# GpSimd forms the start of the residual sum, with the gated offsets, in the joint stage of experts and attention across batches

## The edit

TensorE's transposes of the gates and its products with `offset`, ScalarE's copy of the transposed gates, and VectorE's `begin` and `add_offsets` go. GpSimd forms `x + idle_all + sum over e of gate[e] * offset_all[e]` for the next unit in nine instructions of 128x512 elements, in `begin(t + 1)`, between `root2(t - 2)` and `weigh_values(t - 1)` of its list. VectorE's first `add_out` of a unit reads that sum (`start_r`) in place of `r`. One product at the stage's start spreads the four offsets over all partitions.

```diff
@@ fills_of_A, fills_of_V
-                    at = {1: ("xT", t + 1), 3: ("cT", t - 2), 6: ("y1T", t - 1), 12: ("gT", t + 1)}
+                    at = {1: ("xT", t + 1), 3: ("cT", t - 2), 6: ("y1T", t - 1)}
...
-                fills += [("offsets", t)] if valid(t) else []
@@ gpsimd
-            pool.wait_ge(consts, 16 * len(loads))
+
+            def begin(t):
+
+                own = start_r[:, t % 2]
+                pool.wait_ge(gates_ready, t + 1)
+                pool.wait_ge(x_loaded[t % 3], 16 * (t // 3 + 1))
+                if t == 0:
+                    pool.wait_ge(V.free.sem, taken_from_V("offset_all"))
+                if t >= 2:
+                    pool.wait_ge(O.free.sem, taken_from_O(t - 2, 0))
+                steps.link(pool.tensor_tensor(own, x[:, t % 3], spread(idle_all[:], 1, S), ALU.add))
+                for e in range(E):
+                    steps.link(pool.tensor_tensor(gated[:, e % 2], spread(gates[:, t % 2, :, e], 2, P),
+                                                  spread(offset_all[:, e, :], 1, S), ALU.mult))
+                    ins = pool.tensor_tensor(own, own, gated[:, e % 2], ALU.add)
+                    if e + 1 < E:
+                        steps.link(ins)
+                ins.then_inc(began, 1)
...
+            begin(0)
             for t in range(UNITS + 2):
                 if valid(t - 1):
                     root1(t - 1)
@@
                 if valid(t - 2):
                     root2(t - 2)
+                if valid(t + 1):
+                    begin(t + 1)
                 if valid(t - 1):
                     weigh_values(t - 1)
@@ scalar
-            def take_gT(t):
-                act.wait_ge(A.full.sem, A.to_take(0))
-                bank = A.take()
-                act.activation(gT[:, t % 2, :], bank[0:E, :], ACT.Copy).then_inc(A.free.sem, 1)
@@ vector
-            def begin(t):
-                dve.wait_ge(x_loaded[t % 3], 16 * (t // 3 + 1))
-                after(dve, y1_ready, t)
-                dve.tensor_tensor(r[:], x[:, t % 3], spread(idle_all[:], 1, S), ALU.add).then_inc(began, 1)
-
             def add_out(t, e):
...
+                    after(dve, y1_ready, t)
...
+                held = start_r[:, t % 2] if e == 0 else r
                 for s in range(S):
                     ins = dve.scalar_tensor_tensor(r[:, s, :], bank[:, s * P:(s + 1) * P], gates[:, t % 2, s, e:e + 1],
-                                                   r[:, s, :], ALU.mult, ALU.add)
+                                                   held[:, s, :], ALU.mult, ALU.add)
                 ins.then_inc(O.free.sem, 1)
-
-            def add_offsets(t):
-                dve.wait_ge(V.full.sem, V.to_take(0))
-                bank = V.take()
-                dve.wait_ge(O.free.sem, taken_from_O(t, E - 2))
-                dve.tensor_tensor(r[:], bank[:].rearrange("p (s d) -> p s d", d=P), r[:], ALU.add).then_inc(V.free.sem, 1)
...
+            def spread_offsets():
+                dve.wait_ge(idle_ready, 1)
+                for e in range(E):
+                    ins = dve.tensor_scalar(one_row[:, e, :], offset[:], ident[0:E, e:e + 1], None, ALU.mult)
+                ins.then_inc(idle_ready, 1)
@@ tensor
-            def transpose_gates(t):
...
-            def offsets(t):
...
+                pe.wait_ge(idle_ready, 2)
+                bank = claim_V()
+                pe.matmul(bank[:], ones[:], one_row[:].rearrange("q e d -> q (e d)"), start=True, stop=True).then_inc(V.full.sem, 1)
@@
-                    if n == 12 and valid(t + 1):
-                        transpose_gates(t + 1)
-                    if (t, n) == (0, 5):
-                        transpose_gates(0)
-                    if n == 13 and valid(t):
-                        offsets(t)
```

More of the change, by code:

```diff
@@ L1191, in experts_and_across_batches_stage @@
             fetched.at[n] for n in ("w1", "b1", "w2", "b2", "wr", "br", "ident"))
-        ones = m.sb("ones", [E, P])
+        ones = m.sb("ones", [E, P]); one_row = m.sb("one_row", [E, E, P])
         power = m.sb("power", [P, S]); eps = m.sb("eps", [P, S])
@@ L1200, in experts_and_across_batches_stage @@
         sum_chosen = m.sb("sum_chosen", [P, S]); inv_chosen = m.sb("inv_chosen", [P, S])
-        gates = m.sb("gates", [P, 2, S, E]); gT = m.sb("gT", [E, 2, HALF])
+        gates = m.sb("gates", [P, 2, S, E]); offset_all = m.sb("offset_all", [P, E, P])
+        start_r = m.sb("start_r", [P, 2, S, P]); gated = m.sb("gated", [P, 2, S, P])
         r = m.sb("r", [P, S, P]); stats = m.sb("stats", [P, S, 6]); moments = m.sb("moments", [P, S, 2])
@@ L1225, in experts_and_across_batches_stage @@
         x_loaded = [m.sem(f"x_loaded{i}") for i in range(3)]; stored = [m.sem(f"stored{i}") for i in range(2)]
-        gelu_b1_ready, idle_ready, idle_all_ready, blocks_ready, w_ready = (
-            m.sem(n) for n in ("gelu_b1_ready", "idle_ready", "idle_all_ready", "blocks_ready", "w_ready"))
+        gelu_b1_ready, idle_ready, blocks_ready, w_ready = (
+            m.sem(n) for n in ("gelu_b1_ready", "idle_ready", "blocks_ready", "w_ready"))
         A = m.ring("A", to_act, 0)
@@ L1255, in fills_of_A @@
                 for n in range(CHUNKS):
-                    at = {1: ("xT", t + 1), 3: ("cT", t - 2), 6: ("y1T", t - 1), 12: ("gT", t + 1)}
+                    at = {1: ("xT", t + 1), 3: ("cT", t - 2), 6: ("y1T", t - 1)}
                     if n in at and valid(at[n][1]):
                         fills.append(at[n])
-                    if (t, n) == (0, 5):
-                        fills.append(("gT", 0))
                     if valid(t):
@@ L1265, in fills_of_V @@
         def fills_of_V():
-            fills = [("logits", 0), ("idle",), ("idle_all",)]
+            fills = [("logits", 0), ("idle",), ("idle_all",), ("offset_all",)]
             for t in range(UNITS + 2):
@@ L1328, in add_bias @@
             def add_bias(t):
+                if t == 0:
+                    pool.wait_ge(consts, 16 * len(loads))
                 pool.wait_ge(y1_ready, t + 1)
@@ L1415, in _ @@
                         gate_exponents(t - 1)
-                    if n == 12 and valid(t + 1):
-                        take_gT(t + 1)
                     if n == 12 and valid(t - 1):
                         attention_exponents(t - 1)
-                    if (t, n) == (0, 5):
-                        take_gT(0)
                     if valid(t):
@@ L1462, in add_out @@
                     dve.wait_ge(began, t + 1)
+                    after(dve, y1_ready, t)
                 else:
                     dve.wait_ge(O.free.sem, taken_from_O(t, e - 1))
-                if e == E - 1:
-                    dve.wait_ge(V.free.sem, taken_from_V("offsets", t))
+                held = start_r[:, t % 2] if e == 0 else r
                 for s in range(S):
                     ins = dve.scalar_tensor_tensor(r[:, s, :], bank[:, s * P:(s + 1) * P], gates[:, t % 2, s, e:e + 1],
-                                                   r[:, s, :], ALU.mult, ALU.add)
+                                                   held[:, s, :], ALU.mult, ALU.add)
                 ins.then_inc(O.free.sem, 1)
-            def add_offsets(t):
-                dve.wait_ge(V.full.sem, V.to_take(0))
-                bank = V.take()
-                dve.wait_ge(O.free.sem, taken_from_O(t, E - 2))
-                dve.tensor_tensor(r[:], bank[:].rearrange("p (s d) -> p s d", d=P), r[:], ALU.add).then_inc(V.free.sem, 1)
             def close1(t):
@@ L1558, in keep_idle @@
                 dve.tensor_copy(idle_all[:], bank[:, 0:P]).then_inc(V.free.sem, 1)
-                dve.wait_ge(V.free.sem, taken_from_V("idle_all"))
+                dve.wait_ge(V.full.sem, V.to_take(0))
+                bank = V.take()
+                dve.tensor_copy(offset_all[:].rearrange("p e d -> p (e d)"), bank[:]).then_inc(V.free.sem, 1)
             def prepare_blocks():
@@ L1588, in _ @@
             add_idle()
+            spread_offsets()
             gates_of(0)
@@ L1598, in _ @@
                     normalise1(t - 1)
-                if valid(t):
-                    begin(t)
                 if valid(t - 2):
@@ L1622, in _ @@
                     add_out(t, 2)
-                    add_offsets(t)
                 if valid(t - 1):
```

## The program it belongs to

```python
# fourth layer: experts, E=4, H=512, two per token
logits = xf @ wr + br
topk_vals, topk_idx = jax.lax.top_k(logits, K)
gates = jax.nn.softmax(topk_vals, axis=-1)
h = gelu(einsum('nd,edh->enh', xf, w1) + b1[:, None, :])
y = einsum('enh,ehd->end', h, w2) + b2[:, None, :]
c = einsum('eh,ehd->ed', gelu(b1), w2) + b2        # output of an idle expert
c_sum = c.sum(axis=0)
out = einsum('nk,nkd->nd', gates, y_sel - c_sel + c_sum[None, None, :])
x = _layernorm(x + out)
# fifth layer: attention across the four batches, 16 heads of 8
q, k, v = x @ q_w.T + q_b, x @ k_w.T + k_b, x @ v_w.T + v_b
...
probs = softmax(attn + gate[..., None] * pbias[None])
x = _layernorm(x + (probs @ v) @ out_w.T + out_b)
```

## The kernel as it stood

| what | us |
|---|---|
| median of 3 executions | 2288.81 (2281.15 to 2294.92) |
| the profiled execution's own time | 2302.81 |
| its span in the profile | 2300.6 |
| TensorE (PE) busy in the whole span | 1947.9 (85%) |
| the joint stage in the span | about 592 to 930 |
| busy in 680 to 715 of it: PE, VectorE (DVE), ScalarE (ACT), GpSimd (POOL) | 35.00, 28.75, 18.98, 7.58 of 35.00 |
| granted TensorE clock in the same stretch | 1.00 |

### One profiled run, no edit

The page is one execution under the profiler, slowest core; times in us unless marked ns, Lnnn a source line. Parts: engine busy times, 40 slices in busy tenths (PEclk is TensorE's granted clock), DMA queues, the critical chain, the costliest instruction groups (busy, mean ns, idle before and its releaser), DMA issues. The chain is left out here.

```text
span 2300.6 us, 31903 instructions
## 1 busy us (share of the span) xinstructions
PE 1947.9 (85%) x10615; PEld 1318.9 (57%) x10624; DVE 1580.6 (69%) x3764; ACT 1211.2 (53%) x2479; POOL 631.6 (27%) x791
## 2 busy tenths in 40 slices
PE   7999789996799995799999999978886767765698
PEld 5666644443577773588878878865833333333433
DVE  4555457785278877399999999974066766666398
ACT  3333345652345552588888888841044445455455
POOL 2222138777012222000000000000054555555121
PEclk9999989997799997799999999996588878987699
DMA  2000010000200000000000000005011111112100
GB/s 83 27 27 18 20 70 10 19 10 10 91 10 10 19 6 10 24 1 6 15 6 1 15 6 6 6 13 186 0 34 30 42 40 46 48 47 56 43 24 24
DMA packets 35190, 66.84 MB, mean 29 GB/s; under 512 B 8582, under 2 KB 19854, under 8 KB 34278
## 3 DMA queue, kind: packets, MB, share of 16 engines
q1 hardware_dynamic: 26854, 48.21, 6.1%
q0 software_dynamic: 8192, 16.79, 2.9%
HBM read 52.39 MB, written 12.58 MB: 28 GB/s over the span
## 5 line engine op out<-in xcount | busy, mean ns | idle before, releaser
L2753 PE MATMUL tk_to_act<-tk_keys,tk_xT 128*128 128x512 f32 x512 | 267.7, 674 | 115.3 <-ACT tk_scores L2526 90.6
L2088 DVE SCALAR_TENSOR_TENSOR pk_level<-pk_sums,pk_least 128x1024 f32<-128x1024 f32 x256 | 321.9, 1277 | 22.8 <-ACT pk_sums L1996 21.6
L2451 POOL DMA_INDIRECT tk_values<-top_keys_values,tk_index x256 | 242.2, 946 | 320.4 <-DVE tk_index L2613 244.4
L1996 ACT ACTIVATE pk_sums<-pk_sum 128x512 f32<-128x512 f32 x512 | 278.8, 602 | 94.5 <-PE pk_sum L2216 92.0
L2224 PE MATMUL pk_weights<-product_keys_early_ident,pk_level 128*128 128x128 f32 x2048 | 269.5, 274 | 26.4 <-DVE pk_level L2088 24.4
L2224 PEld LDWEIGHTS pk_weights<-product_keys_early_ident,pk_level 128*128 128x128 f32 x2048 | 225.9, 140 | 53.0 <-DVE pk_level L2088 33.9
L2753 PEld LDWEIGHTS tk_to_act<-tk_keys,tk_xT 128*128 128x128 f32 x512 | 104.1, 213 | 258.8 <-issue 132.1
L2526 ACT ACTIVATE tk_scores<-tk_to_act 128x1024 f32<-128x1024 f32 x128 | 129.3, 1019 | 223.3 <-remote 134.6
L1667 PEld LDWEIGHTS er_outs<-experts_early_w,er_hT 128*128 128x128 f32 x1024 | 134.0, 192 | 59.8 <-issue 56.4
L1102 PE MATMUL ml_outs<-experts_early_we,ml_xT 128*128 128x512 f32 x320 | 162.4, 635 | 3.1 <-DVE ml_r L967 3.1
L2611 DVE MAX8 tk_best<-tk_scores 128x8 f32<-128x4096 f32 x32 | 141.1, 4410 | 33.6 <-ACT tk_scores L2526 33.6
(11 more groups left out here) (393 smaller groups left out, 3751.1 us busy)
## 6 DMA issues: line engine op xcount, KB each, us to landing
tk_scores<-top_keys_compress SPq DMA_DIRECT2D x1, 4096.0 KB
tk_values<-top_keys_values,tk_index POOLq DMA_INDIRECT x256
att_x_proj<-x_first SPq DMA_DIRECT2D x4, 512.0 KB, 5.3
att_x_res<-x_first SPq DMA_DIRECT2D x4, 512.0 KB
x_after_attention<-att_y SPq DMA_DIRECT2D x4, 512.0 KB
ml_x<-x_after_attention SPq DMA_DIRECT2D x4, 512.0 KB, 3.5
experts_early_w<-experts_w SPq DMA_DIRECT2D x2, 1024.0 KB
x_after_attention<-ml_y SPq DMA_DIRECT2D x8, 256.0 KB, 2.0
```

Source lines behind the costliest of these rows:

```text
L1996: act.activation(sums[:, n % SUMS, half * HALF:(half + 1) * HALF], bank[:], ACT.Copy).then_inc(S.free.sem, 1)
L2088: dve.scalar_tensor_tensor(level[:, n % LEVELS, :], sums[:, n % SUMS, :], least[:, t % 2, h:h + 1], sums[:, n % SUMS, :], ALU.is_ge, ALU.m ...
L2451: pool.indirect_dma_start(out=values[:, slot, k, :], out_offset=None, in_=c["values"], in_offset=bass.IndirectOffsetOnAxis(ap=index[slot][ ...
L2753: ins = pe.matmul(bank[:, half * HALF:(half + 1) * HALF], xT[:, b, at * P:(at + 1) * P], keys[:, first:first + HALF], start=True, stop=True)
```

## On the chip

The edit cost 1.3% of the run time.

| | before | after |
|---|---|---|
| median us, 10 executions each | 2289.88 (2277.21 to 2296.31) | 2316.36 (2306.65 to 2329.1) |
| ratio, 95% interval | | 1.0129 (1.0100 to 1.0159) |
| profiled execution: own time, span | 2302.81, 2300.6 | 2317.29, 2315.1 |
| the joint stage, GpSimd's first memset of it to that of the next stage | 339.8 | 375.1 |
| from one weigh_values to the next, mid-stage | 35.77 | 41.5 to 43.0 |

The kernel is slower by 1.3%. (That ratio is the one on record; the quotient of the two medians is 1.0116, inside the interval.) The stage alone is 35.3 us longer in the two profiles. The spans differ by 14.5 us only, as everything outside the stage took 1960.8 us in the one profile and 1940.0 in the other; no run shows why. TensorE has less work and was not idle before; now it is idle.

A forecast was written before the change was run, and what follows sets the result against it. The prediction took the loop over the context through TensorE's chunk 3, with 0.8 us of slack, to bound the kernel: 22 us lost in six units, about 3 us given back at the ends, +19 us, 2308 us, range 2290 to 2324.

The forecast's parts named there:

- TensorE is fully busy: Mid-stage TensorE has no idle time, so a unit costs what its list costs; the change takes at most 1.2 and 0.6 us.
- the loop that matters: From weigh_values over VectorE's reduction, TensorE's chunk 3 and projections to the next weigh_values; work taken from TensorE lies behind chunk 8.
- only the ends of the stage profit: The first and last units, outside the loop over the context, give back about 3 us.
- GpSimd's begin delays weigh_values by 4.5 us: In GpSimd's list, begin can't start before the gates at 731.0 us, so weigh_values starts about 742.6 instead of 738.1.
- 10.4 and 1.2 for contention: GpSimd's begin: nine instructions of 1.075 us with 0.08 us between are 10.4 us; excluding VectorE's two-operand sums adds 1.2.
- The loop with the least slack: Context finished at 710.27 us, taken by TensorE at chunk 3 at 711.05, so this loop has 0.8 us of slack.
- The loop grows by 3.7 us in six units: The 4.5 us delay of weigh_values less the slack, in each of units 1 to 6: 22 us.
- The way to a faster kernel: Instructions fit before the probabilities or slack is larger; TensorE's 1.5 us per unit come through: 12 us less, 2277; faster 0.14.

## Afterwards

### Why the time came out above the forecast, and by the road it did not name

The main cause: nine GpSimd instructions stand beside VectorE's scores of the attention. Each holds up VectorE's instructions with two SBUF operands and its tensor_scalars until it ends, and the scores take 9.25 us in place of 4.99. A chain of in-order waits carries this to TensorE: a unit goes from 35.77 us to 40.03 (measured with TensorE's idle time filled), and to 42.0 on average as TensorE's clock falls after its idle time. With the nine instructions left out the whole loss was gone (ratio 0.9993). Six units of 4.3 us are 26 us and six of 2.0 are 12; the first and last units give about 2 us back, and the stage measured 35 us more in the profiles. The whole kernel measured 26.5 us more in the medians (ratio 1.0129); what made up for the rest lies outside the stage, and no run shows it.

Point by point:

- *TensorE is fully busy, and what is taken from it per unit lies outside the loop that matters, so only the ends of the stage profit, by about 3 us.* That nothing comes through mid-stage held, but by another loop than was meant. With the work taken away and GpSimd given nothing in its place, the unit stayed at 35.77 us, TensorE idled 1.66 us in each, for ScalarE's evictions and not for the context, and the kernel took 0.9993 (0.9977 to 1.0008) of the time before. The interval leaves room for the 3 us, but in the profiles the stage took 340.2 us in place of 339.8.
- *GpSimd's begin delays weigh_values by 4.5 us.* From the gates' end to weigh_values were 7.1 us before and 11.8 after, 4.7 us more. The size was right, the split was not. Nine instructions took 11.3 us where 10.4 and 1.2 for contention were put down: the additions take 1.26 us, not 1.075, and GpSimd itself hardly waited. Contention fell on VectorE, whose scores grew by 4.26 us and whose last instruction of the probabilities by 0.41 (0.43 to 0.84). These make 4.7 us too: the probabilities were ready at 750.70 us, 0.29 us after begin's end, so weigh_values would have been late without GpSimd's queue too. The two delays were not separated on the chip.
- *The loop with the least slack closes at chunk 3, over the context, with 0.8 us.* This is the step that failed. A second loop had no slack at all: projections, VectorE's scores, ScalarE's exponents at chunk 12, the eviction of the hidden chunk, TensorE's next hidden chunk. TensorE waited there, 5.92 us a unit, and not for the context. The loop at chunk 3 is real but lay behind: with begin held until the scores were done, weigh_values came 9.2 us late and TensorE waited 8.4 us a unit for the context (1.0254). With ScalarE's exponents moved three chunks back the wait moved to chunk 3 and the time stayed (1.0154), but the same move without GpSimd's nine instructions also made TensorE wait there, 25.4 us in seven waits (1.0087), so it doesn't separate the two loops.
- *The loop grows by 3.7 us in six units.* It grew by 4.26 at full clock, as there was no slack to subtract. The clock had no term in the sum. After 5.92 us without work the granted clock was 0.50, the 1.2 GHz level, and two pairs of chunks took 6.5 us in place of 3.5. With the idle time filled by products that nobody reads, the clock stayed at 1.00 (2.4 GHz) and the stage was 11 us shorter. These two terms, 3 us and 12 us, are what the sum lacked of the stage's 35 us. That the time of 2316 us still fell near the forecast of 2308 is in part luck: the medians grew by some 9 us less than the stage did in the profiles, and the loop over the context, at 35.77 less 0.8 and plus 4.7, is by estimate 39.7 us long, close to the 40.03 of the loop that was overlooked.
- *The way to a faster kernel: the nine instructions fit before the probabilities are ready, or the slack is larger.* They did not fit: 11.3 us against the 7.1 us available. And with the nine instructions left out altogether, TensorE's 1.5 us a unit did not come through either.

The Trainium skill, page "SBUF — State Buffer", section "SBUF: two separate sides", says that VectorE and GpSimd take a shared pair of SBUF ports as an exclusive lock for a whole instruction, VectorE when it reads two SBUF operands or runs in a two-port mode. The trace agrees for two operands: 0.42 us became 1.54 for such an instruction, while the add_out from PSUM stayed at 1.12 and a reduction at 0.58. A tensor_scalar went from 0.20 to 1.06; in which mode it ran, no row shows.

The Trainium skill, page "Perfetto Trace Analysis", section "Identifying the Most-Contended Engine", says that the busy share of TensorE's products is no good measure of how close it is to its roofline. How close TensorE was to it, no run here shows. What the runs show is that 35.00 of 35.00 us busy did not mean that less work saves time: with its gate transposes and offset products gone it idled 1.66 us a unit, and the unit stayed at 35.77 us.

### What to carry to other kernels

Work moved to a free engine has a place in time: look at what the neighbour that shares its SBUF access does in just that stretch, and price the neighbour's stretched instructions rather than the moved ones. Before taking a loop's slack from one wait, follow every in-order list that the delayed value passes through, here ScalarE's, where one late activation holds all evictions behind it. An engine at 100% can still be paced by a loop of equal length, and then work taken from it comes back as a wait; and a wait of several us on TensorE may be paid a second time in its clock.

### What the runs showed of the hardware that was not expected

A VectorE tensor_scalar with a single SBUF tensor was held up by GpSimd about as long as instructions with two were (0.20 to 1.06 us, beside 0.22 to 1.18), while VectorE's reductions and reciprocals beside it were not held at all. In the changed kernel GpSimd lost next to nothing by it: its additions of 128x512 took 1.26 to 1.33 us and its products 1.05 to 1.11. Where VectorE began as early as GpSimd, it was the other way: with ScalarE's exponents moved back, an instruction of VectorE with two SBUF operands and an addition of GpSimd both began at 745.88 us, and VectorE's took its usual 0.42 us and the addition 1.55.
